# Two heads by 64 dims per partition column for the scores, reversed expert tiles, biases by TensorE

**Profile.** One profiled execution on the slowest core, in us unless ns is written; L12 is line 12 of the kernel. 1 busy time (PEld: TensorE's weight loads), 2 busy tenths in 40 slices (PEclk: granted clock), 3 DMA queues, 4 the chain that ended last, 5 costly groups with the idle time before them and its releaser, 6 DMA issues. The chain is left out here.

```text
span 956.3 us, 27002 instructions
## 1 busy us (share of the span) xinstructions
PE 864.4 (90%) x8022; PEld 659.4 (69%) x8023; DVE 661.6 (69%) x1751; ACT 592.9 (62%) x1655; POOL 634.0 (66%) x622
## 2 busy tenths in 40 slices
PE   6899998999999999999999998349999999999991
PEld 6678877778778778878878776326665666666660
DVE  4678899898998898899899999624443434434430
ACT  4478877878877877878878876224444444444440
POOL 2646667677768768767867765525667666667652
PEclk9899999999999999999999999769999999999996
DMA  7203222222221231231221221127778777887982
GB/s 233 67 22 84 64 72 57 63 51 74 62 67 59 63 90 33 67 88 32 76 79 32 70 74 26 39 53 121 127 123 128 120 127 122 121 131 127 121 118 34
DMA packets 169467, 79.28 MB, mean 83 GB/s; under 512 B 129674, under 2 KB 162146, under 8 KB 169410
## 3 DMA queue, kind: packets, MB, share of 16 engines
q1 hardware_dynamic: 153730, 59.87, 27.3%
q0 software_dynamic: 15680, 18.69, 13.1%
HBM read 36.57 MB, written 18.29 MB: 57 GB/s over the span
## 5 line engine op out<-in xcount | busy, mean ns | idle before, releaser
L629 ACT ACTIVATE e<-bank,nmx 128x77 f32<-128x77 f32 x512 | 123.6, 326 | 87.0 <-DVE nmx L785 86.4
L1165 POOL DMA_INDIRECT out_dram<-wql,pair x71 | 112.7, 1587 | 68.8 <-issue 52.4
L1127 POOL TENSOR_TENSOR ql<-qp,qh 128x512 bf16<-128x512 f32 x64 | 78.9, 1233 | 70.8 <-ACT qh L666 69.9
L1115 POOL TENSOR_TENSOR qt<-qs,cst 128x512 f32<-128x512 f32 x64 | 83.1, 1298 | 52.9 <-ACT qs L704 41.2
L791 DVE TENSOR_TENSOR pTl<-bank,pTh 77x512 bf16<-77x512 f32 x128 | 86.9, 679 | 24.8 <-ACT pTh L621 24.5
L1153 POOL DMA_INDIRECT wkh<-xn_rows,pair x71 | 72.8, 1025 | 36.1 <-issue 19.8
L621 ACT ACTIVATE pTh<-bank 77x512 f16<-77x512 f32 x128 | 76.1, 594 | 18.3 <-PE bank L443 16.4
L443 PE MATMUL bank<-cst,e 128*77 128x128 f32 x512 | 77.8, 275 | 2.0 <-ACT e L629 2.0
L390 PE MATMUL bank<-kbd,qh 128*128 128x308 f16 x256 | 76.0, 297 | 2.2 <-DMA kbd<-kst 2.2
L390 PE MATMUL bank<-woh,oTh 128*128 128x256 f16 x256 | 69.7, 272 | 8.2 <-DVE xres L833 7.9
L1145 POOL DMA_INDIRECT pair_list<-rec,adr x64 | 65.7, 1026 | 16.0 <-issue 11.3
(11 more groups left out here) (219 smaller groups left out, 3067.1 us busy)
## 6 DMA issues: line engine op xcount, KB each, us to landing
stage<-in_L_ffn_w_kernel_dram SPq DMA_DIRECT2D x32, 256.0 KB
kbd<-kst SPq DMA_DIRECT2D x128, 38.5 KB
xin<-in_x_dram SPq DMA_DIRECT2D x16, 256.0 KB
stage<-in_L_ffn_wo_kernel_dram SPq DMA_DIRECT2D x16, 256.0 KB
xres<-in_x_dram SPq DMA_DIRECT2D x16, 256.0 KB
out_dram<-xres SPq DMA_DIRECT2D x16, 256.0 KB, 2.2
xn_rows<-xn SPq DMA_DIRECT2D x16, 256.0 KB, 2.2
cin<-in_ctx_dram SPq DMA_DIRECT2D x16, 77.0 KB
```

The lines of the kernel that those rows point to most:

```text
L629: last = nc.scalar.activation(e[:, j % 2, cols], bS[j % 2][:, cols], ACT.Exp, bias=nmx[:, j % 2, h:h + 1])
L1115: Q.tensor_tensor(qt2[:, :, :], qs[:, ::-1, :], sines, ALU.mult).then_inc(s["qt2_done"], 1)
L1127: Q.tensor_tensor(ql[:, g, :, :], qp[:, :, :], qh[:, g, :, :], ALU.subtract).then_inc(s["q_ready"], 1)
L1165: Q.indirect_dma_start(out, bass.IndirectOffsetOnAxis(pair[:, kk, 0:1], 0), yw[:, kk % 4, :], None, compute_op=ALU.add).then_inc(s[f"scatt ...
```

**Starting point.**

- median of three runs: 960.79 us (960.06 to 961.86)
- the profiled execution: 958.22 us, span 956.3 us
- mean granted TensorE clock: 0.974
- PE busy: 864.4 us, 90%
- DVE busy: 661.6 us, 69%
- POOL busy: 634.0 us, 66%
- ACT busy: 592.9 us, 62%

**Computes.**

```python
def rope(x):                      # cos, sin: [positions, 64]
    x1, x2 = (x[..., 0::2], x[..., 1::2])
    rot = jnp.stack([-x2, x1], axis=-1).reshape(x.shape)
    return x * cos + rot * sin

def attention(x, ctx):
    q = rope(heads(ln(x) @ Wq + bq))
    k = rope(heads(ln(ctx) @ Wk + bk))
    v = heads(ln(ctx) @ Wv + bv)
    scores = jnp.einsum('bhqd,bhkd->bhqk', q, k) * (1.0 / np.sqrt(64))
    scores = jnp.where(valid, scores, -jnp.inf)
    out = jnp.einsum('bhqk,bhkd->bhqd', softmax(scores), v)
    return join(out) @ Wo + bo

def experts(x):                   # per token, two of eight experts
    w, i = top_k(x @ gate, 2); w = softmax(w)
    return sum(w[s] * ((silu(x @ w0[i[s]]) * (x @ w1[i[s]])) @ wo[i[s]]) for s in (0, 1))

x = x + jnp.tanh(g_xattn[0]) * attention(layernorm(x), ctx)
x = x + jnp.tanh(g_ffn[0]) * experts(layernorm(x))
```

**Change tried.** Queries and keys now have two heads by 64 dims (32 even, then 32 odd) per partition column, two such pairs per group. A score matmul then contracts over all 64 dims of two heads at once and is 2 x 77 = 154 columns wide; there are as many as before, six per unit. The exchange of even and odd dims for the rotation goes across partitions and is done by DMAs (`swap_halves`). The key bias enters by one matmul per half into the product's PSUM bank, so that ScalarE evicts the four tiles at once; the output bias enters by one matmul per batch in place of GpSimd's additions. The query and key biases are put into the new layout by sixteen small DMAs in the set-up. The steps of several operations move. The tiles of the experts run in reverse order, and the last batch's routing records have tiles of their own.

```diff
+PW = 2 * SK
...
+        qsw, ksw = sb("qsw", [P, 2, S], f32), sb("ksw", [P, 2, 2, SK], f32)
...
-        K_AT = ((3, 1), (7, 1))
-        V_AT = ((5, 1), (1, 0))
+        K_AT = ((3, 1), (5, 1))
+        K_TURN, K_SPLIT, K_PLACE = ((5, 1), (7, 1)), ((6, 1), (1, 0)), ((6, 1), (1, 0))
+        V_AT = ((7, 1), (1, 0))
         X_AT, C_AT = (1, 1), (2, 1)
-        HI_AT, LO_AT, RECORDS_AT = (2, 4, 5), (3, 6, 6), {7: (0,), 0: (1,), 1: (2,), 2: (3,)}
+        HI_AT, LO_AT, RECORDS_AT = (2, 4, 4), (3, 5, 6), {7: (), 0: (0,), 1: (1,), 2: (2,), 3: (3,)}
...
+        def swap_halves(sp, to, frm, name):
+
+            for at in (0, P // 2):
+                sp.dma_start(to[at:at + P // 2, :], frm[P // 2 - at:P - at, :]).then_inc(s[name], 16)
+
         def sync_step(sp, b, j):
             if j == 0 and has(b):
 
@@ -246,14 +258,22 @@
                 sp.dma_start(stage[:, 0, :], one(w0_v, b)).then_inc(s["w_in"], 16)
                 sp.dma_start(stage[:, 1, :], one(w1_v, b)).then_inc(s["w_in"], 16)
                 sp.dma_start(stage[:, 2, :].rearrange("p (c d) -> p c d", d=D), one(w2_v, b)).then_inc(s["w_in"], 16)
-            for half, rel in due(b, j, K_AT, 2):
+            for g, rel in due(b, j, Q_AT, 1):
+                c = b + rel
+                wait(sp, "p0_free", turn(P0, f"Q{g}", b, rel) + 1)
+                swap_halves(sp, qsw[:, :, :].rearrange("p r s -> p (r s)"), qs[:, :, :].rearrange("p r s -> p (r s)"), "q_swapped")
+            for half, rel in due(b, j, K_PLACE):
 
                 c = b + rel
                 wait(sp, "k_lo", c * 2 + half + 1)
-                for h in range(HG):
-                    rows = slice(h * 32, h * 32 + 32)
-                    sp.dma_start(kbd[rows, half, :, :, :, h * SK:(h + 1) * SK].rearrange("p w g a k -> p (w g a) k"),
+                for at in range(0, P, 32):
+                    rows, u = slice(at, at + 32), at // 32 % 2
+                    sp.dma_start(kbd[rows, half, :, :, :, u * SK:(u + 1) * SK].rearrange("p w g a k -> p (w g a) k"),
                                  kst[rows, :, :, :, :].rearrange("p w g a k -> p (w g a) k")).then_inc(s["k_placed"], 16)
+            for half, rel in due(b, j, K_AT, 1):
+                c = b + rel
+                wait(sp, "p1_free", turn(P1, f"K{half}", b, rel) + 1)
+                swap_halves(sp, ksw[:, :, :, :].rearrange("p g r k -> p (g r k)"), ks[:, :, :, :].rearrange("p g r k -> p (g r k)"), "k_swapped")
...
+            for n, to, frm in ((2, bqp, bqc), (3, bkp, bkc)):
+                sp.wait_ge(s["bias_ready"], n)
+                for a in range(2):
+                    for h in range(HG):
+                        at = a * 64 + (h % 2) * 32
+                        sp.dma_start(to[at:at + 32, h // 2::2], frm[h * 32:h * 32 + 32, a::2],
+                                     allow_slow_non_contiguous=True).then_inc(s["bias_put"], 16)
...
+            nc.tensor.matmul(bP1[:, 0:GW], krow[:, :], kpick[:, half * 4:half * 4 + 4, :].rearrange("p c k -> p (c k)"),
+                             start=True, stop=False, skip_group_check=True)
             for i in range(4):
                 g, a = 2 * half + i // 2, i % 2
                 for k in range(KC):
                     last = mm3(pe, bP1[:, i * SK:(i + 1) * SK], wkh[:, k, g, a, :], wkl[:, k, g, a, :],
-                               cTh[:, k, :], cTl[:, k, :], k == 0, k == KC - 1)
+                               cTh[:, k, :], cTl[:, k, :], False, k == KC - 1, check=False)
...
-                    wait(pe, "k_placed", (b * 2 + g // 2 + 1) * HG * 16)
+                    wait(pe, "k_placed", (b * 2 + g // 2 + 1) * 4 * 16)
                 cols = slice(t * P, (t + 1) * P)
-                for a in range(2):
-                    last = mm3(pe, dst, qh[:, g, a, cols], ql[:, g, a, cols], kh[:, g // 2, g % 2, a, :], kl[:, g // 2, g % 2, a, :],
-                               False, a == 1, check=False)
+                for pr in range(2):
+                    last = mm3(pe, dst[:, pr * PW:(pr + 1) * PW], qh[:, g, pr, cols], ql[:, g, pr, cols],
+                               kh[:, g // 2, g % 2, pr, :], kl[:, g // 2, g % 2, pr, :], False, True, check=False)
...
+                    nc.tensor.matmul(bY[:, :], sel[:, :], cxr[:, :].unsqueeze(1).broadcast_to([P, T, D]), start=True, stop=False,
+                                     skip_group_check=True)
                 for c in range(2):
                     last = mm3(pe, bY[:, t * D:(t + 1) * D], oTh[:, jj % 2, c, :], oTl[:, jj % 2, c, :],
-                               woh[:, 2 * g + c, :], wol[:, 2 * g + c, :], jj == 0 and c == 0,
+                               woh[:, 2 * g + c, :], wol[:, 2 * g + c, :], False,
...
-                wait(act, "kt2_done", c * 2 + half)
-                for i in range(4):
-                    g, a = 2 * half + i // 2, i % 2
-                    last = nc.scalar.activation(ks[:, i // 2, a, :], bP1[:, i * SK:(i + 1) * SK], ACT.Identity,
-                                                bias=bkc[:, 2 * g + a:2 * g + a + 1])
-                last.then_inc(s["p1_free"], 1)
+                wait(act, "k_swapped", (c * 2 + half) * 2 * 16)
+                nc.scalar.activation(ks[:, :, :, :].rearrange("p g a k -> p (g a k)"), bP1[:, 0:GW], ACT.Copy).then_inc(s["p1_free"], 1)
...
+                wait(act, "q_swapped", (c * G + g) * 2 * 16)
                 wait(act, "qt2_done", c * G + g)
                 for a in range(2):
                     last = nc.scalar.activation(qs[:, a, :], bP0[:, a * S:(a + 1) * S], ACT.Identity,
-                                                bias=bqc[:, 2 * g + a:2 * g + a + 1])
+                                                bias=bqp[:, 2 * g + a:2 * g + a + 1])
...
-                r = raw.rearrange("p (k g q a) -> p k g a q", k=KC, g=G, a=2)
+                r = raw.rearrange("p (k c u i a) -> p k a c u i", k=KC, u=2, i=32, a=2)
+                h = hi[:, :, :, :, :].rearrange("p k g r (a u i) -> p k a (g r) u i", a=2, i=32)
                 for k in range(KC):
-                    nc.scalar.activation(hi[:, k], r[:, k], ACT.Copy, scale=g[:, k:k + 1]).then_inc(s["w_hi"], 1)
+                    for a in range(2):
+                        last = nc.scalar.activation(h[:, k, a], r[:, k, a], ACT.Copy, scale=g[:, k:k + 1])
+                    last.then_inc(s["w_hi"], 1)
...
-            act.wait_ge(s["bias_ready"], 3)
+            act.wait_ge(s["bias_put"], 256)
...
-                wait(dve, "xc_done", b * T)
+                wait(dve, "xres_in", b * 16)
...
-            wait(dve, "list_out", c * 16 * T * TOPK)
+            if not which:
+                wait(dve, "list_out", c * 16 * T * TOPK)
...
-            link(V.tensor_scalar(tabe[:, :], etf[:, :], float(NE - 1), float(KC), ALU.min, ALU.mult))
-            link(V.tensor_tensor(tabc[:, :], clf[:, :], jcol, ALU.add))
+            link(V.tensor_scalar(tabe[:, :], etf[:, ::-1], float(NE - 1), float(KC), ALU.min, ALU.mult))
+            link(V.tensor_tensor(tabc[:, :], clf[:, ::-1], cst[:, C_J:C_J + TILES][:, ::-1], ALU.add))
...
-                wait(pool, "p1_free", turn(P1, f"K{half}", b, rel) + 1)
+            for g, rel in due(b, j, Q_AT, 2):
+                c = b + rel
+                wait(pool, "q_swapped", (c * G + g + 1) * 2 * 16)
+                wait(pool, "qp_done", c * G + g)
+                Q.tensor_tensor(qt2[:, :, :], qsw[:, :, :], sines.unsqueeze(1).broadcast_to([P, 2, S]), ALU.mult).then_inc(s["qt2_done"], 1)
+            for half, rel in due(b, j, K_TURN):
+                c = b + rel
+                wait(pool, "k_swapped", (c * 2 + half + 1) * 2 * 16)
                 wait(pool, "kp_done", c * 2 + half)
-                Q.tensor_tensor(kt2[:, :, :, :], ks[:, :, ::-1, :], sines[:, :, 0:SK].unsqueeze(1).broadcast_to([P, 2, 2, SK]),
-                                ALU.mult).then_inc(s["kt2_done"], 1)
-            for half, rel in due(b, j, K_AT, 1):
+                Q.tensor_tensor(kt2[:, :, :, :].rearrange("p g a k -> p (g a) k"), ksw[:, :, :, :].rearrange("p g a k -> p (g a) k"),
+                                sines[:, 0:SK].unsqueeze(1).broadcast_to([P, 4, SK]), ALU.mult).then_inc(s["kt2_done"], 1)
...
-            for g, rel in due(b, j, Q_AT, 1):
-                c = b + rel
-                wait(pool, "p0_free", turn(P0, f"Q{g}", b, rel) + 1)
-                wait(pool, "qp_done", c * G + g)
-                Q.tensor_tensor(qt2[:, :, :], qs[:, ::-1, :], sines, ALU.mult).then_inc(s["qt2_done"], 1)
-            if j == 2 and has(b - 1):
-
-                wait(pool, "xres_in", b * 16)
-                for t in range(T):
-                    Q.tensor_tensor(xres[:, t, :], xres[:, t, :], cx[:, :], ALU.add).then_inc(s["xc_done"], 1)
```

(91 more changed lines are left out.)

25 lines of the change are left out of this document (13 added, 12 removed).

**Forecast.** TensorE was taken to set the attention stage's pace, with VectorE the limit after the change. 961 us less 32 us for sixteen batches plus 3 us of set-up gave 932 us, range 916 to 950 us.

**Effect.** The kernel now needs 9.0% more time.

The changed kernel takes 1046.47 us (1045.71 to 1050.82, four runs) against 961.07 us before: 1.090 times, with a 95% interval of 1.087 to 1.093. It is 85 us slower. The profiled execution has a span of 1043.9 us against 956.3 us, 87.6 us more, at a mean granted clock of 0.959 (before: 0.974). From 150 to 600 us of the span, in the attention stage, the granted clock was 1.00 in both, so the clock is not what makes the changed kernel slower there.

The account below looks back on a forecast made before the run.

Parts of the forecast that it names:

- the narrower score matmuls save TensorE 2.7 us a batch: Attention stage: 154-column scores save 3.1 us per batch, bias matmuls add 0.26 and 0.21 us; TensorE falls to 31.2 us.
- the batch follows it down to VectorE's 32.5 us plus a little: Attention stage: VectorE becomes the limit, the period falls from 35.5 to about 33.5 us, 32 us over sixteen batches.
- the query chain gets longer by a step: Attention stage: partition swaps, now DMAs, lengthen the query chain by a step; named as counting against the gain, without a time.
- the swaps move more bytes: Attention stage: swaps of queries and keys move about 1.3 MB more per batch; named against the gain, without a time.
- at worst the swaps queue behind the expert weights: Head of each batch: GpSimd and VectorE wait behind 768 KB of weights, 1 us a batch, about 980 us; slower: 0.07.
- the other moves cost nothing: Schedule of the batch: operations moved to other steps get no term of their own in the forecast sum.
- the set-up costs 3 us: Set-up: sixteen small bias transfers come ahead of the first products, priced at 3 us.
- the reversed tiles bring nothing: Expert tiles: they run in the other order with the same work, priced at nothing.

**Why the prediction was wrong.**

The forecast was 932 us, a gain of 29 us; measured were 1046.5 us, a loss of 85 us. The main cause is the new schedule: the operations of queries, keys, values, expert weights and routing records were put at other steps of the batch. With the exchange of even and odd dims left out and every operation at its old step the new layout took 953.7 us; the new steps alone brought that to 1016.0 us (62 us), and the exchange, before a mere choice of tile and now DMAs (the swaps), brought it to 1046.5 us (30 us). Taken apart by the distance to the kernel before in the same comparison, the 62 us are: the moved weight splits and routing records 16 us, the moved keys and values another 17 us, the sine product of the queries one step later and ahead of the keys' operations 29 us. These parts come from single runs and are good to a few us; the granted clock, 0.96 to 0.98 in them where the kernels before and after have 1.00, is in them too. The key swap queued behind a placement takes 27 us of the last 30 us.

**That the narrower score matmuls save TensorE 2.7 us a batch and that the batch follows it down to VectorE's 32.5 us plus a little: failed, and this is the step that made the forecast a gain.** The matmuls came 0.067 us apart, as estimated. But TensorE's busy time fell by only 1.5 us a batch with old steps and no exchange (19.6 us in 450 us) and by 1.8 us in the changed kernel, so the 2.7 us were too large. And with old steps and no exchange fifteen batches took 512.4 us against 512.5 us: the busy time came back as waits. Of these, 19.7 us in 450 us were for the placed second key half, once a batch and 0.8 to 2.8 us each, where the kernel before waited 0.4 us in all. Before, TensorE took these keys mostly some 5.15 us after the first of their four placements was issued; with old steps and no exchange it had them 5.8 to 7.3 us after. The prediction had no such wait: it took VectorE for the next limit, with 3 us of room, where the keys' way over GpSimd and the placing DMAs already ended just in time. VectorE was busy 91% of the stage before and 90% then, so it may hold the batch as well. Which of the two does, and why the placements landed later, stays open: no run made VectorE faster or placed the keys sooner with old steps.

**That the query chain gets longer by a step and the swaps move more bytes: named, and given no price.** The step is what costs: the query product one step later took the kernel, without any swap, from 26.7 us to 55.9 us above the one before. In 450 us GpSimd then waited 126.1 us for ScalarE's copy of the query sum, instead of 65.5 us. By the program one buffer holds one query group, so with the product a step later VectorE's sum and ScalarE's eviction of the next group need it within the same step. The bytes cost next to nothing: 91 instead of 58 GB/s, with 3 us between the two runs.

**That at worst the swaps queue behind the expert weights, 1 us a batch: the right kind of cause at the wrong place, and too small.** A batch got 5.5 to 5.9 us longer. The key swap queues behind the placement of the other key half in SyncE's program, whose wait for GpSimd's split holds back everything issued after it, and GpSimd then waits 5.5 us for that swap. The swap is issued 0.11 us after the last placement, 10 us after its data was there. The Trainium skill has the rule on the page "DMA: Bandwidth & Descriptors", section "Anatomy of one DMA — SWDGE (gpsimd) path": a DMA's wait is made on the issuing sequencer before dispatch, and not by the DMA engines. The section is on GpSimd's own path; this trace agrees for SyncE, with these 0.11 and 10 us. With the swap issued first the kernel took 1018.9 us (1.061 of before, 1.058 to 1.064).

**That the other moves cost nothing, by silence: failed.** Only moving the weight splits and record stores, among old steps, took the kernel from 6.5 us below the one before to 9.9 us above it. Moving the keys and values as well added 17 us, of which the later first key half is not the cause: put back one step, it left the time at 991.1 us, against 990.7 us. What remains, the second key half ahead of the values of the first half, follows by difference and was not run by itself. A part of the price can be seen on VectorE, whose small routing operations now meet GpSimd's long ones. These are VectorE and GpSimd in the changed kernel:

```profile
316.99 1.09 POOL L1170 TENSOR_TENSOR kt<-ksw,cst 128x308 f32<-128x308 f32 x1
...
317.45 0.66 DVE L966 TENSOR_SCALAR den<-ed 128x2 f32<-128x2 f32 x1
...
318.21 0.85 POOL L1178 TENSOR_TENSOR kp<-kt 128x308 f32<-128x308 f32 x1
...
318.30 0.81 DVE L970 TENSOR_TENSOR prod<-oh,pos 128x32 f32<-128x32 f32 x1
```

An operation on 2 elements a partition ends at 318.11 us, right after GpSimd's at 318.08 us; the next one shown ends at 319.11 us, GpSimd's at 319.06 us. The same 2-element operation took 157 ns on average in the kernel before and 615 ns after. The Trainium skill, "SBUF — State Buffer", section "SBUF: two separate sides", says that VectorE and GpSimd share a port pair as an exclusive lock for a whole instruction, for VectorE where its operation runs in a two-port mode or has two inputs in SBUF, against a GpSimd operation that reads SBUF. By that rule the stretch is waiting and not work, and these ends agree; the second of the two operations has two inputs in SBUF. VectorE's busy time per batch rose from 32.5 to 35.4 us. How much of the 85 us that is has not been isolated.

**That the set-up costs 3 us: too small.** The first key product came 7.2 us later, behind sixteen small bias transfers that take SyncE 10.4 us to issue. With old steps and no exchange the first residual sum came 4.6 us late, with all of the change 17.7 us, which holds longer batches too.

**That the reversed tiles bring nothing: wrong by 8 us, to the good.** Before, the last scatters waited one for the other while TensorE was idle. From the last residual sum to the end the kernel took 351.3 us before and 343.5 us after, and the first gather came 23.4 and 23.5 us after that sum, so the gain lies in the tiles. The order of the tiles was not run by itself.

**What to carry to other kernels.**

In a software pipeline across engines that work in order, the step of an operation is a part of its cost: price each moved line of the schedule, ask which engine needs its result in the same step, and try the schedule without the new work before counting the gain of that work. A DMA whose issue stands behind another one's wait is late by that wait, so put those whose data is ready first. Busy shares do not show which results come just in time: before counting on a shorter busiest engine, look how long before their use its operands are ready. Here the placed keys were ready with hardly any room, and the second engine was busy 91% of the stage.

**What was not expected of the hardware.**

33 GB/s more between SBUF tiles (58 to 91 GB/s), 21 to 36% of the DMA engines' time with it, left the kernel's time within 0.3%. The mean length of a VectorE operation of 2 elements was 157 ns in the kernel before and 615 ns after, where it stands beside a long operation of GpSimd and ends with it. TensorE's granted clock, 1.00 from 60 us to the end of the attention stage before, averaged 0.96 from 150 to 600 us in the run with no swaps and 0.98 with old steps; in the run with old steps it was 0.65 in the 3.6 us that began within a wait of 2.1 us for placed keys. It does not simply follow how busy TensorE is: in the changed kernel it was 1.00 over the same stretch with TensorE busy 78% of it, and with no swaps 0.96 at 84%. How much time the lower clock took was not measured.
